# Attention with a softmax-routed expert layer on eight cores: the stacked operands transposed by DMA, normalisation moved to GpSimd, maxima spread through DRAM

**Profile.** The page is one execution under the profiler, slowest core; times in us unless marked ns, Lnnn a source line. Parts: engine busy times, 40 slices in busy tenths (PEclk is TensorE's granted clock), DMA queues, the critical chain, the costliest instruction groups (busy, mean ns, idle before and its releaser), DMA issues.

```text
span 168.4 us, 2897 instructions; the slowest of 8 cores (167.1 to 168.4 us)
## 1 busy us (share of the span) xinstructions
PE 163.2 (97%) x1046; PEld 122.1 (73%) x1046; DVE 149.0 (89%) x259; ACT 133.0 (79%) x147; POOL 16.1 (10%) x24
## 2 busy tenths in 40 slices
PE   6999999989999999999999999999999999999993
PEld 6988787753376745888677867667854878888993
DVE  1779999999999999999999799999999977999624
ACT  3068999999999978999979898789789999954000
POOL 4304700420440000000000000000000000000000
DMA  4989930000000960000000001500005000000002
GB/s 84 132 290 335 172 52 0 0 0 0 6 0 0 251 253 0 0 0 0 0 4 0 0 4 41 208 0 2 0 4 216 33 0 4 2 0 4 0 4 62
DMA packets 5438, 9.10 MB, mean 54 GB/s; under 512 B 432, under 2 KB 3504, under 8 KB 4912
## 3 DMA queue, kind: packets, MB, share of 16 engines
q1 hardware_dynamic: 5424, 8.91, 20.0%
HBM read 8.65 MB, written 0.26 MB: 53 GB/s over the span
## 4 chain that ended last, share of the span: by engine, by line
PE 77%; DVE 10%; DMA 5%; ACT 5%; issue 1%; SPq 1%; DVEq 0%
PE ring L263 15%; PE ring L265 14%; PE ring L264 14%; PE pvb L371 9%; PE ring L449 6%; DMA acc<-phi 5%; PE ring L357 3%; PE bank L390 2%; PE pvb L449 2%; PE bank L403 2%; PE bank L392 2%; PE bank L391 2%; DVE probs L724 1%; DVE W_sb L665 1%; ACT LT L495 1%
## 5 line engine op out<-in xcount | busy, mean ns | idle before, releaser
L565 ACT ACTIVATE E<-ring 128x1024 f32<-128x1024 f32 x56 | 56.4, 1030 | 6.4 <-PE ring L265 6.1
L740 DVE SCALAR_TENSOR_TENSOR acc<-E,acc 128x1024 f32<-128x1024 f32 x48 | 58.4, 1221 | 3.0 <-ACT E L565 1.0
L263 PE MATMUL ring<-phi_h,xT_h 128*128 128x512 f32 x112 | 45.5, 406 | 0.0
L265 PE MATMUL ring<-phi_h,xT_l 128*128 128x512 f32 x112 | 43.8, 391 | 0.0
L264 PE MATMUL ring<-phi_l,xT_h 128*128 128x512 f32 x112 | 43.7, 390 | 0.0
L558 ACT ACTIVATE probs<-ring 128x1024 f32<-128x1024 f32 x32 | 31.1, 1029 | 2.6 <-PE pvb L371 1.5
L263 PEld LDWEIGHTS ring<-phi_h,xT_h 128*128 128x128 f32 x112 | 21.0, 188 | 9.4 <-issue 2.7
L265 PEld LDWEIGHTS ring<-phi_h,xT_l 128*128 128x128 f32 x112 | 21.0, 188 | 4.6
L264 PEld LDWEIGHTS ring<-phi_l,xT_h 128*128 128x128 f32 x112 | 21.1, 188 | 3.8
L371 PE MATMUL pvb<-probs,V 128*32 128x512 f32 x128 | 16.2, 601 | 0.0
L449 PE MATMUL ring<-y,LT 128*128 128x129 f32 x96 | 13.2, 275 | 0.0
(11 more groups left out here) (130 smaller groups left out, 224.5 us busy)
## 6 DMA issues: line engine op xcount, KB each, us to landing
W_sb<-W SPq DMA_DIRECT2D x4, 1024.0 KB, 6.7
W_sb<-x_rest SPq DMA_DIRECT2D x7, 256.0 KB, 7.0
acc<-phi SPq DMA_DIRECT2D x4, 256.0 KB, 7.8
y<-b SPq DMA_DIRECT2D x4, 256.0 KB, 9.7
x<-x_own SPq DMA_DIRECT2D x2, 128.0 KB, 2.6
out<-x SPq DMA_DIRECT2D x4, 64.0 KB, 1.6
work<-wq_t SPq DMA_DIRECT2D x1, 192.0 KB, 5.0
wp<-wp_t SPq DMA_DIRECT2D x1, 64.0 KB, 7.8
```

The costliest lines, as they stand in the source:

```text
L263: nc.tensor.matmul(dst, st_h, mv_h, start=True, stop=False)
L265: return nc.tensor.matmul(dst, st_l, mv_h, start=False, stop=True)
L565: nc.scalar.activation(E[:, d % E_RING, :], src, ACT.Exp).then_inc(ring_read, 1)
L740: nc.vector.scalar_tensor_tensor(out=dst, in0=E[:, d % E_RING, :], scalar=MOST, in1=dst, op0=ALU.min, op1=ALU.add).then_inc(sum_out, 1)
```

**Old kernel.**

| what | value |
|---|---|
| median time | 170.29 us |
| profiled execution | 170.17 us, span of its slowest core 168.4 us |
| PE (TensorE matmul) busy | 163.2 us (97%) |
| DVE (VectorE) busy | 149.0 us (89%) |
| ACT (ScalarE) busy | 133.0 us (79%) |
| POOL (GpSimd) busy | 16.1 us (10%) |
| chain that ended last | PE 77%, DVE 10%, DMA 5%, ACT 5% |

**Computes.**

```python
# x (8,512,128); w_qkv (384,128); w_proj (128,128); phi (128,64,32); W (64,128,128); b (64,128)
xn = layernorm(x)                                   # no weights
# attention, H = 16 heads of D = 8
q, k, v = split(xn @ w_qkv.T); q = rms_norm(q); k = rms_norm(k)
y = softmax(q @ k.T * D**-0.5) @ v
Vn = v / max(norm(v), 1e-12)
y = y - sum(y * Vn, axis=-1) * Vn
attn = y @ w_proj.T
# soft experts, N = 64 of P = 32 slots
logits   = einsum('bmd,dnp->bmnp', xn, phi)
dispatch = softmax(logits, axis=0)                  # over the 8 batches
combine  = softmax(logits over (n, p))              # over the 2048 slots of a token
slots = einsum('bmd,bmnp->bnpd', xn, dispatch)
ye    = einsum('bnpd,nde->bnpe', slots, W) + b
ffn   = einsum('bnpd,bmnp->bmd', ye, combine)
out = x + attn + ffn
```

**Modification.** Seven things change together. The four DMA transposes for queries and four for keys, issued by SyncE, take the place of the 32 TensorE transposes and four ScalarE copies. The high half of the fp16 split goes from VectorE to ScalarE. The scaling of the seven other batches goes from VectorE to GpSimd. The row maxima go through a line in DRAM by two DMAs from GpSimd, and the diagonal, the eight matmuls and the copy out of PSUM go. The warm-up has 10 matmul calls instead of 16. phi is laid out on the host by chunk, the first chunk in two halves that are loaded, converted and used separately. PLAN_TEXT has a new order.

```diff
-WARM_UP, FILLERS = 16, 3
+WARM_UP, FILLERS = 10, 3
+SCALED_ON_POOL = (1, 2, 3, 4, 5, 6, 7)

 PLAN_TEXT = """
-    stats0 norm0 wq xT0 phi0 stats1 phi1 warm0 warm1 qkv0 stats2 norm1 qkv1 L0 norm2 qkv2 L1 qkv3 rmsA phi2 phi3
-    L2 stats3 xT1 L3 xT2 rmsB L4 norm3 L5 rmsC split0 values L6 D0 D1 xT3 split1 stats4 D2 stackT0 stats5
-    stackT1 L7 stackT2 D3 stackT3 D4 norm4 A0 warm2 A1 norm5 A2 A3 xT4 D5 A4 pv0 stats6 pv1 A5 A6 xT5 norm6 A7
+    stats0 norm0 warm0 wq xT0 stats1 phi0 warm1 qkv0 qkv1 phi1 stats2 norm1 qkv2 own qkv3 rmsA phi2 stats3 warm2
+    L0 norm2 L1 xT1 rmsB norm3 L2 L3 phi3 L4 stats4 rmsC D0 L5 xT2 stats5 norm4 split0 values D1 split1 xT3
+    stats6 norm5 L6 D2 D3 xT4 L7 D4 D5 xT5 norm6 D6 stats7 D7 D8 xT6 norm7 A0 A1 D9 A2 A3 pv0 A4 xT7 D10 D11
...
             sp.dma_start(wq_raw, wq_t).then_inc(wq_in, 16)
+            for half in range(2):
+                sp.dma_start(phi_raw[:, half * CW // 2:(half + 1) * CW // 2], phi_first[half]).then_inc(first_in[half], 16)
             for k in range(OTHERS):
-                if k < CH:
-                    sp.dma_start(phi_raw[:, k * CW:(k + 1) * CW], phi[:, k * CW:(k + 1) * CW]).then_inc(phi_in[k], 16)
+                if 0 < k < CH:
+                    sp.dma_start(phi_raw[:, k * CW:(k + 1) * CW], phi_other[k - 1]).then_inc(phi_in[k], 16)
...
+            for which in range(2):
+                sp.wait_ge(split_out, which + 1)
+                for t in range(TT):
+                    sp.dma_start_transpose(stackT[:, which, :, t * P:(t + 1) * P],
+                                           stack[:, which, t * H:(t + 1) * H].rearrange("p h f d -> p (h f d)")).then_inc(stack_in, 16)
...
             def scores(step):
-                read_done(pe, ("stackT", 3))
+                pe.wait_ge(stack_in, 16 * 2 * TT)
...
-            def stack_T(step):
-                which, pair = divmod(step[1], 2)
-                dst = bank_slot(step).bitcast(F16)
...
-                        last = nc.tensor.transpose(dst[:, (n * TT + t) * P:(n * TT + t + 1) * P],
-                                                   stack[:, which, at:at + HG].rearrange("p h f d -> p (h f d)"), ident16[:])
...
-            def maxima_to_all(step):
...
-                    last = nc.tensor.matmul(dst[:, t * P:(t + 1) * P], ones[:], diag[:, t, :], start=True, stop=True)
...
+            def split_high(which):
...
+                act.wait_ge(rms_out, 6 + which)
+                copy(hi, src).then_inc(high_out, 1)
...
+                if n in SCALED_ON_POOL:
+                    other = x_stage[:, n - 1]
+                    gp.wait_ge(rstd_out, n + 2)
+                    for t in range(TT):
+                        nc.gpsimd.tensor_scalar(other[:, t, :], other[:, t, :], mean_var[:, n, t, 0:1], rstd[:, n, t:t + 1],
+                                                ALU.subtract, ALU.mult).then_inc(scaled[n - 1], 1)
...
+            def spread_maxima():
+                read_done(gp, ("maxT", 0))
+                nc.gpsimd.dma_start(max_line.rearrange("t p -> p t"), row_max[:], allow_slow_non_contiguous=True).then_inc(line_out, 16)
+                gp.wait_ge(line_out, 16)
+                nc.gpsimd.dma_start(max_all, max_line.rearrange("t p -> (t p)").unsqueeze(0).to_broadcast([P, NT])).then_inc(max_in, 16)
...
             def subtract_max(c):
-                read_done(dve, ("maxB", 0))
+                dve.wait_ge(max_in, 16)
```

More of the change, by code:

```diff
@@ L72 @@
 PLAN_TEXT = """
-    stats0 norm0 wq xT0 phi0 stats1 phi1 warm0 warm1 qkv0 stats2 norm1 qkv1 L0 norm2 qkv2 L1 qkv3 rmsA phi2 phi3
-    L2 stats3 xT1 L3 xT2 rmsB L4 norm3 L5 rmsC split0 values L6 D0 D1 xT3 split1 stats4 D2 stackT0 stats5
-    stackT1 L7 stackT2 D3 stackT3 D4 norm4 A0 warm2 A1 norm5 A2 A3 xT4 D5 A4 pv0 stats6 pv1 A5 A6 xT5 norm6 A7
[L76 to L82, removed]
+    stats0 norm0 warm0 wq xT0 stats1 phi0 warm1 qkv0 qkv1 phi1 stats2 norm1 qkv2 own qkv3 rmsA phi2 stats3 warm2
+    L0 norm2 L1 xT1 rmsB norm3 L2 L3 phi3 L4 stats4 rmsC D0 L5 xT2 stats5 norm4 split0 values D1 split1 xT3
+    stats6 norm5 L6 D2 D3 xT4 L7 D4 D5 xT5 norm6 D6 stats7 D7 D8 xT6 norm7 A0 A1 D9 A2 A3 pv0 A4 xT7 D10 D11
+    max1 pv1 max2 A5 A6 D12 D13 pv2 max3 A7 A8 D14 max4 D15 D16 max5 A9 A10 max6 pv3 D17 squares yT0 D18 A11
+    max7 D19 D20 A12 A13 pv4 pv5 disp0 maxT low0 D21 D22 D23 D24 disp1 D25 Y0 D26 low1 disp2 D27 D28 D29 slots0
+    A14 sub0 A15 D30 D31 pv6 A16 A17 sub1 pv7 low2 yT1 y0 A18 A19 D32 D33 D34 D35 A20 A21 pv8 pv9 Y1 sub2 disp3
+    D36 D37 D38 low3 D39 D40 A22 A23 slots1 disp4 A24 A25 low4 pv10 pv11 yT2 D41 D42 D43 disp5 Y2 D44 D45 D46
+    D47 D48 D49 D50 low5 D51 disp6 D52 D53 D54 y1 pv12 A26 sub3 A27 A28 slots2 A29 A30 low6 maxB pv13 A31 comb0
+    pv14 y2 pv15 yT3 D55 comb1 Y3 tail C0 C1 C2 C3 disp7 comb2 fin low7 comb3 slots3 C4 y3 C5 AOT C6 proj out C7
 """
@@ L108 @@
 RING = {s: k for k, s in enumerate(s for s in PLAN if s[0] in ("L", "A", "D"))}
-BANK_WORK = [s for s in PLAN if s[0] in ("xT", "qkv", "stackT", "Y", "slots", "y", "maxT", "maxB", "AOT", "proj")]
+BANK_WORK = [s for s in PLAN if s[0] in ("xT", "qkv", "Y", "slots", "y", "maxT", "AOT", "proj")]
 BANKS = {s: k for k, s in enumerate(BANK_WORK)}
-ON_SCALAR = ("qkv", "stackT")
+ON_SCALAR = ("qkv",)
 READS = {s: sum((r[0] in ON_SCALAR) == (s[0] in ON_SCALAR) for r in BANK_WORK[:k]) for k, s in enumerate(BANK_WORK)}
@@ L120, in bank_before, with program @@
     return BANK_WORK[same[-1]] if same else None
-def program(nc, x_own, x_rest, wq_t, wp_t, phi, W, b, out):
+def program(nc, x_own, x_rest, wq_t, wp_t, phi_first, phi_other, W, b, out):
     ctx = ExitStack()
@@ L141, in program @@
         disp_l = nc.alloc_sbuf_tensor_at("disp_l", [P, 2, TT, CW], F32R, offset=at_acc)
-        ident, ident16, ones = sb("ident", [P, P]), sb("ident16", [P, P], F16), sb("ones", [P, P])
+        ident = sb("ident", [P, P])
         x = sb("x", [P, TT, C])
@@ L168, in program @@
         inv_Z = sb("inv_Z", [P, TT])
+        max_line = nc.dram_tensor("max_line", (TT, P), F32, kind="Internal").ap()
         AO = work[:, 0]
         AOT = dx[:, 0].rearrange("p t c -> p (t c)")
-        diag = top[:, 1].rearrange("p (t m) -> p t m", t=TT)
         max_all = top[:, 0]
@@ L188, in program @@
         x_in = [sem("x_in0"), sem("x_in1")]
-        wq_in, wp_in, bias_in = sem("wq_in"), sem("wp_in"), sem("bias_in")
-        phi_in = [sem(f"phi_in{c}") for c in range(CH)]
+        stack_in, wq_in, wp_in, bias_in = sem("stack_in"), sem("wq_in"), sem("wp_in"), sem("bias_in")
+        first_in, phi_in = [sem("first_in0"), sem("first_in1")], [sem(f"phi_in{c}") for c in range(CH)]
         rest_in = [sem(f"rest_in{j}") for j in range(OTHERS)]
         W_in = [sem(f"W_in{c}") for c in range(CH)]
+        line_out, max_in = sem("line_out"), sem("max_in")
         stored = sem("stored")
@@ L203, in program @@
         wq_out, rms_out, split_out = sem("wq_out"), sem("rms_out"), sem("split_out")
+        high_out = sem("high_out")
         squared_out, lnms_out, guess_out = sem("squared_out"), sem("lnms_out"), sem("guess_out")
-        sum_out, top_out, rmax_out, diag_out = sem("sum_out"), sem("top_out"), sem("rmax_out"), sem("diag_out")
+        sum_out, top_out, rmax_out = sem("sum_out"), sem("top_out"), sem("rmax_out")
         vv_out, fin_out, invZ_out, total_out = sem("vv_out"), sem("fin_out"), sem("invZ_out"), sem("total_out")
@@ L209, in program @@
         phil_out = [sem(f"phil_out{c}") for c in range(CH)]
-        scaled = sem("scaled")
+        scaled = [sem(f"scaled{j}") for j in range(OTHERS)]
         V_out, vsq_out, shift_out = sem("V_out"), sem("vsq_out"), sem("shift_out")
@@ L316, in own_logits @@
                 pe.wait_ge(xTh_out, 1)
-                pe.wait_ge(phih_out, 2 * u // SUB + 1)
+                pe.wait_ge(phih_out, u + 1 if u < 2 else u // 2 + 2)
                 for n in range(2):
@@ L322, in own_logits @@
                     nc.tensor.matmul(dst[:, n, :], phi_h[:, s], xT_l[:, 0, :], start=False, stop=False)
-                    pe.wait_ge(phil_out[2 * u // SUB], 1)
+                    pe.wait_ge(phil_out[u // 2], 2 if u == 1 else 1)
                     last = nc.tensor.matmul(dst[:, n, :], phi_l[:, s], xT_h[:, 0, :], start=False, stop=True)
@@ L330, in differences @@
                 read_done(pe, ("xT", j + 1))
-                pe.wait_ge(phil_out[c], 1)
+                pe.wait_ge(phil_out[c], 1 if c else 2)
                 for n in range(2):
@@ L336, in differences @@
                 last.then_inc(ring_filled, 1)
-            def stack_T(step):
-                which, pair = divmod(step[1], 2)
-                dst = bank_slot(step).bitcast(F16)
[L341 to L345, removed]
-                        last = nc.tensor.transpose(dst[:, (n * TT + t) * P:(n * TT + t + 1) * P],
-                                                   stack[:, which, at:at + HG].rearrange("p h f d -> p (h f d)"), ident16[:])
-                last.then_inc(bank_filled, 1)
             def scores(step):
```

(65 more changed lines are left out.)

**Forecast.** The prediction took TensorE to bound the kernel, with VectorE just behind until 50 us. From 170.3 us it took 2.6 for removed TensorE work, 1.0 for an earlier start and 2.0 for holes: 164.7 us, range 161.8 to 168.3 us.

**Effect.** Change in run time: +13.0%.

The changed kernel takes 194.39 us (median of 4 runs, 192.37 to 203.81) against 170.45 us: slower, by a ratio of 1.1298 (1.1264 to 1.1331). Runs that came out over 1.5% above the fastest of their kernel are left out of the ratios and comparisons (195.74 and 203.81 us here, which leaves 192.37 and 193.04 us with 192.7 us as their middle, and one run of 187.84 us with the scaling moved back), and on the chip of the last two experiments some cores ran at a clock near 0.84 in every kernel, the one before included (190.74 us), so those two are read from the spans of the cores that kept a clock of 0.96 or more.

The account below looks back on a forecast made before the run.

Parts of the forecast that it names:

- several steps stand between the maxima and their first use: Row maxima through DRAM: latency that no row prices, covered by several steps before the first subtraction; no size given.
- the end 2 us for the relief of VectorE: Holes in TensorE's work, almost all before 52 us: VectorE loses 7.8 us scaling and 1.4 us split, giving 2 us.
- the way to the other side: GpSimd scales much more slowly than VectorE's 340 ns or slows VectorE, so D steps wait; chance of slower 0.12.
- 5 us of new idle time on TensorE: TensorE, if GpSimd's scaling is slow: 5 us of new idle time beyond the gain.
- the 172 us given with it: Whole kernel, if slow GpSimd scaling leaves TensorE newly idle for 5 us beyond the gain: 172 us.
- the transposes that it had reach the scores late: Start of the scores, A0: in the slower case the eight DMA transposes reach it late; no separate size.
- the new order as harmless: Step list: eight L and nine D steps ahead of A0 and several after the maxima cover DMA latency; no loss counted.
- the small parts as a gain: Start: shorter warm-up gives 1.0 us; earlier phi chunk and ScalarE copies saved, less two split copies, fill the same holes.
- the 9.2 us that the prediction counted: VectorE's work removed by moving scaling and split; most of the 9.2 us becomes slack under a saturated TensorE.
- the 1.0 us forecast: Kernel start: with ten warm-up calls ending near 5.5 us, the first transposes start about 1 us earlier.
- the sum: Whole kernel: 170.3 less 2.6 (TensorE work gone), 1.0 (earlier start) and 2.0 (holes) gives 164.7 us.
- the step with unknown latency: Eight DMA transposes before A0: latency that no row prices, with eight L and nine D steps put ahead of A0.

Follow-up runs that it names:

- the last two experiments: Scaling and maxima undone, plus TensorE stack transposes with ScalarE copies: span 178.9 to 180.9 us; the same with the old step list: 169.3 to 170.4 us.

**Why the prediction was wrong.**

The prediction was 164.7 us with a range of 161.8 to 168.3 us. Measured were 194.39 us, a ratio of 1.130.

**Main cause: the trip of the maxima through DRAM.** The prediction said that several steps stand between the maxima and their first use, so that the latency would not show; it gave no number for the latency. The changed kernel sends the maxima at 82.80 us, VectorE wants them at 98.4 us and can use them at 111.12 us. A lead of 16 us was there; the trip took 28 us, of which 21.4 us went by until 2 KB in 512 single elements of four bytes had been written. With the maxima spread by matmuls again, and nothing else changed, the kernel took 182.09 us instead of 192.7 us; with the scaling on VectorE in both kernels it is 176.26 against 186.5 us. The differences are 10.6 and 10.2 us, nearly half of the loss. The new list of steps has its part in this: in the kernel before, 26.7 us lie between the end of the reduction (79.97 us) and the first subtraction (106.63 us), so the same trip would have cost little there by this count, an estimate that no run tested. ScalarE also stood still for 5.4 us in this stretch, and how the loss is shared between its stop and VectorE's wait was not isolated. With the same bytes written in 128 runs of 16 bytes GpSimd waited 4.3 us for the write instead of 21.4 us (1.8 to 4.4 us over the eight cores), and VectorE not at all for the maxima; that kernel took 187.46 us in its one run, with four subtractions that hold VectorE 6.6 us longer in all because of the layout. The Trainium skill, "DMA: Bandwidth & Descriptors", section Specifications, says that transfers under 512 bytes are done by read-modify-write. By that, both writes are slow ones, with pieces of four and of 16 bytes. Here the wait fell from 21.4 to 4.3 us between these two sizes, so what separates the two runs is how finely the bytes are cut; they show no more of the mechanism than that.

**Second cause: the scaling on GpSimd.** The prediction gave the end 2 us for the relief of VectorE, and named slow scalings on GpSimd only as the way to the other side. That way is part of what happened. Its 5 us of new idle time on TensorE is near the 5.8 to 6.2 us measured for it, though the 172 us given with it does not follow (5 us on top of 164.7 us make 169.7 us, on top of 170.3 us 175.3 us), and the transposes that it had reach the scores late did not. One scaling takes at least 0.78 us on GpSimd, 0.945 us on average, against 0.340 us on VectorE, and the differences, transposes and D steps that need it wait: VectorE idles 11.3 us for the scaled batches, GpSimd 9.0 us for the statistics that stand behind those waits in VectorE's queue, and TensorE is busy for 39.88 us of the stretch from 9.5 to 60 us, where it was busy for 49.47 us. With the scaling back on VectorE alone it is busy for 43.66 us of that stretch and the kernel took 186.5 us, 6.2 us less; with the maxima by matmul in both kernels the gain is 5.8 us. What is still missing in that stretch belongs to the third part. Freeing a full engine is worth nothing if the work stays on the same chain and gets slower there.

**Third, the rest: 5.7 us.** The prediction took the new order as harmless and the small parts as a gain. With both moves undone the kernel still took 176.26 us against 170.59 us. With the old order and the TensorE transposes back as well, the cores at full clock had a span near 170.0 us, against 173.6 us with the new order and DMA transposes, and about 168.1 us before. So some 3.6 us belong to order and DMA transposes together, which were not told apart, and 1.9 us to the split on ScalarE, the shorter warm-up and phi by chunk. In the first part, with both moves undone, TensorE stands still for 1.65, 1.21 and 0.53 us ahead of D steps between 20 and 40 us, each time until VectorE has just finished a low half of transposed differences; the new order asks for these earlier. Of the second part, the trace puts a wait of 2.59 us of VectorE on ScalarE's queue right behind a split copy; that share is read from the trace and was not isolated.

**What was right, and bought nothing.** VectorE lost 7.3 us of work, if not the 9.2 us that the prediction counted, and the matmuls for the maxima are gone. Two of its differences alone took 1.1 us longer each. The shorter warm-up lets the first transposes of the tokens start at 6.45 us instead of 7.82 us, more than the 1.0 us forecast, but in the new order the first L step starts at 11.37 us, where it started at 10.79 us before. These are gains on TensorE's work; the sum counted them as gains on the time because TensorE had been busy without a break. That holds only as long as it stays fed. A stretch in which VectorE was at 39.19 of 40.50 us had no spare time in which to wait for another engine, and the change put new waits there, seven of them for GpSimd. The eight DMA transposes were the step with unknown latency that I had worried about. They were issued one after the other from 34.41 to 44.83 us, with a median of 2.5 us to landing, and the first score step at 46.72 us followed right behind a token transpose that had itself waited for GpSimd.

**The clock.** In the stretch in which TensorE stood idle for the 2.20 us up to 54.55 us, and had been short of work before, the granted clock of that core fell to its lower level of 1.2 GHz: the matmuls behind it start 0.43 us apart, 0.23 us otherwise, and the mean from 50 to 60 us is 0.67. It fell again in the stretch from 100 to 120 us, to a mean of 0.83. With the maxima by matmul only the first drop is left (0.71 from 50 to 60 us, 1.00 from 100 to 120 us), with the scaling on VectorE only the second (1.00 and 0.83), and with both moves undone the clock of the core profiled stays at 1.00. So each drop goes with the idle time of one of the two moves, and is part of what that move cost.

**What to carry to other kernels.**

A DMA that stands in for on-chip work is to be priced by its number of pieces, not its bytes, and that latency held against the lead which the order of steps gives it: here 28 us against 16 us, where the old order had left 26.7 us. Before work moves from a full engine to an idle one, follow what waits for that work; if its consumer is next in the full engine's own queue, the move makes that engine wait for the slower one. A fixed order tuned around one set of latencies has to be priced together with them, with the moves taken out one by one.

**What the runs showed of the hardware.**

512 writes of four bytes from SBUF to one 2 KB line in DRAM, issued from GpSimd, had GpSimd wait 21.4 us on the core shown; 128 writes of 16 bytes 4.3 us. On three other cores the first wait was only 9.1 to 10.3 us and the read-back took the longer, up to 17.6 us; the whole trip took 26 to 28 us everywhere, and VectorE waited 10.8 to 13.3 us on all eight. The share of busy DMA does not show this: the packets of the write stand in the trace by 84.8 us, and from 85 to 105 us GpSimd's queue has none. While the four-byte writes were waited for, loading of instructions also slowed down. The queues of the changed kernel from 98 to 112 us:

```profile
q0 software_dynamic: 80, 0.26, 25.2%
q1 hardware_dynamic: 84, 0.69, 11.6%
q8 instruction: 1, 0.02, 3.0%
```

That one instruction packet took 3.0% of 16 engines' 14 us, or 6.7 us, where the others of its size in this run took about 1 us. In the same stretch ScalarE stood for 5.4 us with nothing to wait for but "remote", and TensorE for 2.2 us inside a row of expert matmuls. Neither wait occurs with the maxima by matmul or with 16-byte runs, so both are put down to the four-byte writes; how these bring them about is not shown. The packet shown is not the reason as it stands: both engines went on at 104.9 us, while it was under way from 100.7 to 107.4 us, and on four of the eight cores it came after ScalarE's wait and took about 1 us.

GpSimd's scaling takes 0.79 us in the median, but up to 3.0 us. The tile view of the scalings, whose columns are min/median/max, and VectorE's timeline beside the slowest:

```profile
L916 POOL TENSOR_SCALAR W_sb<-W_sb,mean_var,rstd x28: 783/790/3004, 11.1 to 52.9; 128x128 f32<-128x128 f32 x28
```

```profile
33.17 1.22 DVE L723 TENSOR_TENSOR probs<-work,probs 128x1024 f16<-128x1024 f32 x1
34.30 0.69 DVE L736 TENSOR_SCALAR acc<-E 128x1024 f32<-128x1024 f32 x1
34.91 1.22 DVE L723 TENSOR_TENSOR probs<-work,probs 128x1024 f16<-128x1024 f32 x1
```

The slowest scaling began at 33.62 us and ended at 36.62 us, just after VectorE's second split; the next slowest, 2.53 us, ran from 41.21 to 43.74 us beside two additions with two inputs in SBUF. The Trainium skill, "GPSIMD Engine Reference", section Key points, says that GpSimd shares its SBUF interfaces with VectorE and contends with VectorE instructions that have two SBUF inputs, and the trace agrees. It goes the other way as well: two of VectorE's differences of two SBUF operands took 1.8 us instead of 0.69 us, both while GpSimd subtracted a chunk of phi.
